# Rounding the key and query parts on GpSimd instead of ScalarE, from the third batch of cross attention on

## The chip, the cores and the metric

One core of one Trainium2 chip runs the whole program. The metric is device time in microseconds, the median of the runs of one kernel. The engines are TensorE (PE in the rows; its weight loads are PEld), VectorE (DVE), ScalarE (ACT), GpSimd (POOL) and SyncE (SP, whose queue SPq issues transfers).

## What is computed

Two decoder layers over a batch of 16 sequences of 128 tokens, model width 256, in six stages with a layer norm after each. The change touches one stage only, the second: cross attention of the first layer.

```python
q = split_heads(x @ Wq.T + bq)                 # 16 heads of 8 features
k = split_heads(ctx @ Wk.T + bk)
v = split_heads(ctx @ Wv.T + bv)
scores = einsum('bhqd,bhkd->bhqk', q, k) / sqrt(128)
out = einsum('bhqk,bhkd->bhqd', softmax(scores), v)
x = layernorm(x + out @ Wo.T + bo)
```

In the terms of the reference the 16 batches of 128 tokens are folded into 4 rows of 128 features by 256 positions for this stage; the kernel's batch `b` is one of 16 pieces of [128, 256].

## The kernel before, in words

The stages run one after another, each in a block of its own with its own semaphores: A self attention, B cross attention, C feed-forward with experts, D low-rank attention, E a recurrence, F a mixture of experts. Within a block every engine has its own program, and the programs meet only in semaphores. Each engine works through its program strictly in order.

**Stage B** (line 518 on). Queries and keys are needed with more precision than bf16 has, so each float32 value is written as three bf16 parts whose sum it is: part 0 is the value rounded, part 1 the rounded remainder, part 2 what then remains. A score matmul multiplies stacked parts (`QS`, `KS`, 48 rows of a head's 8 features, and two rows more for the negated row maximum), so that one bf16 matmul gives the precise score.

The stage is a software pipeline over rounds `r` from 0 to 18, written with `rounds` (line 581): rounds 0 to 2 unrolled, rounds 3 to 10 in a hardware loop over four rounds a pass, the rest unrolled. In round `r` four batches are in the works, interleaved over the 16 heads `h`:

- batch `r + 2`: its query and key projection (PE, h = 11, lines 723 and 724), then the splitting in three parts;
- batch `r`: its scores for the row maximum (PE line 758, into `m_ps`), reduced by DVE (line 836), and its values (PE line 805, ACT line 708);
- batch `r - 2`: its scores once more with the maximum taken off (PE line 749, into `s_ps`), exp on ACT (line 685), and the product with the values (`attend`, PE line 737);
- batch `r - 3`: the heads' outputs are copied, turned, normalised and projected (lines 780 to 800 on PE, 823 to 842 on DVE, 688 to 703 on ACT), and the residual row is added.

`m_ps` and `s_ps` have two buffers each. PE may begin line 758 for a head only when DVE has reduced the head before the last, and line 749 only when ACT has taken the exp of the head before the last. PE's own order puts line 749 ahead of line 758 in each head, and `attend` after heads 1, 5, 9 and 13.

**The splitting of batch b = r + 2** goes like this. ACT's `take_qk` (h = 12) copies both projections out of PSUM with their biases to `full` (lines 668 and 669, `qk_taken`), and rounds `full` to `part[:, 0]` (line 673, `part0`). POOL's `split` subtracts that from `full` into `rest` (line 644, `rest0`). ACT's `second_part` (h = 15) rounds `rest` to `part[:, 1]` (line 677, `part1`). POOL subtracts again into `part[:, 2]` (line 646, `part2`). SP's `stack` then sends the parts to a DRAM tensor (line 603, `parts_out`) and, when that has landed, back in the stacked layout by six transfers (lines 614 and 615); behind them in SP's order stand two transfers with the row maxima of the batch before (line 622). The stacked tensors are read two rounds after `take_qk`.

POOL's other work in a round is the copy of a context piece to `cin` (line 655) behind the split, and in rounds 0 to 2 memsets of `V` (lines 651 and 652). The diff leaves both alone.

**The end of a round on DVE.** After the last reduction, three small instructions split the 32 negated maxima of each partition in a bf16 part and a remainder: `high` (line 851, float32 to bf16), `pair[:, :, 0]` (line 853, bf16 to float32) and `pair[:, :, 1]` (line 854, a subtraction of two SBUF tensors). Then come the 16 reductions of the next round. Lines 851 and 853 are separated by a semaphore wait; 853 and 854 are not.

Of the kernel before, what the change touches and what calls it, by code (L numbers as in the profile page):

```python
# [22 lines left out]
ALU = mybir.AluOpType  # L23
# [3 lines left out]
P = 128  # L27
B = 16
D = 256
# [28 lines left out]
def reached(eng, sem, count):  # L58

    if not isinstance(count, int) or count > 0:  # L60
        eng.wait_ge(sem, count)
# [456 lines left out]
def cross_attention(nc, room, A, X, ident, eps):  # L518
# [24 lines left out]
    bq = room.sb("bq", [P, 1])  # L543
    full = room.sb("full", [P, 2, D])
    rest = room.sb("rest", [P, 2, D])
    part = room.sb("part", [P, 3, 2, D], BF16)
    cin = [room.sb(f"cin{j}", [P, D]) for j in range(2)]
    QS = [room.sb(f"QS{j}", [P, H, D], BF16) for j in range(R)]
# [21 lines left out]
    zero_ready, v_cleared, parts_out, zeroed, stacked, shifted = room.sems(  # L570
        "zero_ready v_cleared parts_out zeroed stacked shifted")
    cleared = [room.sem(f"cleared{j}") for j in range(R)]
    qk_made, qk_taken, v_made, v_ready = room.sems("qk_made qk_taken v_made v_ready")
    bq_ready, part0, part1, part2, rest0 = room.sems("bq_ready part0 part1 part2 rest0")
    m_made, max_ready = room.sems("m_made max_ready")
    high_ready, pair_ready, pair_turned, shift_ready = room.sems("high_ready pair_ready pair_turned shift_ready")
    s_made, p_ready, pv_done = room.sems("s_made p_ready pv_done")
    oT_copied, nat_made, inv_ready, o_ready = room.sems("oT_copied nat_made inv_ready o_ready")
    onT_made, onT_copied, y_made = room.sems("onT_made onT_copied y_made")

    def rounds(eng, work):

        for r in range(R - 1):
            work(r, r)
        with eng.Fori(R - 1, B - 2 * R, R) as r:
            for n in range(R):
                work(r + n, (R - 1 + n) % R)
        for r in range(B - R - 1, B + 3):  # L590
            work(r, r % R)

    def exists(b):
        return not isinstance(b, int) or 0 <= b < B

    with nc.Block() as block:
# [40 lines left out]
        @block.gpsimd  # L637
        def _(pool):
            nc.gpsimd.memset(zero[:], 0.0).then_inc(zero_ready, 1)

            def split(b):

                pool.wait_ge(part0, b + 1)
                nc.gpsimd.tensor_tensor(rest[:], full[:], part[:, 0], ALU.subtract).then_inc(rest0, 1)  # L644
                pool.wait_ge(part1, b + 1)
                nc.gpsimd.tensor_tensor(part[:, 2], rest[:], part[:, 1], ALU.subtract).then_inc(part2, 1)

            def work(r, j):
                if isinstance(r, int) and r < R - 1:
                    for n in (0, 1) if r == 0 else (r + 1,):  # L650
                        nc.gpsimd.memset(V[n][:, :, :, FD + 1:VW], 0.0)
                        nc.gpsimd.memset(V[n][:, :, :, FD:FD + 1], 1.0).then_inc(v_cleared, 1)
                if exists(r):
                    reached(pool, v_made, r - 1)
                    nc.gpsimd.tensor_copy(cin[j % 2][:], ctx[:, bass.ds(r * D, D)]).then_inc(cin_ready, 1)
                if exists(r + 2):
                    split(r + 2)

            split(0)
            split(1)  # L660
            rounds(pool, work)

        @block.scalar
        def _(act):
            def take_qk(b):
                act.wait_ge(qk_made, b + 1)
                reached(act, part2, b)
                nc.scalar.activation(full[:, 0], a_ps[:, 0], ACT.Identity, bias=bq[:], scale=SCALE)
                nc.scalar.activation(full[:, 1], a_ps[:, 1], ACT.Identity,
                                     bias=bias[:, 1:2]).then_inc(qk_taken, 1)  # L670
                act.wait_ge(qk_taken, b + 1)
                reached(act, parts_out, b * 16)
                nc.scalar.copy(part[:, 0], full[:]).then_inc(part0, 1)  # L673

            def second_part(b):
                act.wait_ge(rest0, b + 1)
                nc.scalar.copy(part[:, 1], rest[:]).then_inc(part1, 1)

            def work(r, j):
                for h in range(H):  # L680
                    if exists(r - 2):
                        act.wait_ge(s_made, (r - 2) * H + h + 1)
                        if h % HB == 0:
                            reached(act, pv_done, (r - 2) * (H // HB) + h // HB - 1)
                        nc.scalar.activation(pr[h % (2 * HB)][:], s_ps[h % 2][:], ACT.Exp).then_inc(p_ready, 1)  # L685
                    if h == 3 and exists(r - 3):
                        act.wait_ge(pv_done, H // HB * (r - 2))
                        nc.scalar.copy(oT[:, 2:4], o_ps[1][:]).then_inc(oT_copied, 1)
                    if h == 12 and exists(r + 2):
                        take_qk(r + 2)  # L690
                    if h == 15 and exists(r + 2):
                        second_part(r + 2)
                    if h == 4 and exists(r - 1):
                        act.wait_ge(pair_turned, r)
                        reached(act, shifted, 32 * (r - 1))
                        nc.scalar.copy(shift[:], a_ps[0:NPAR * H, 1]).then_inc(shift_ready, 1)
                    if h == 9 and exists(r - 3):
                        act.wait_ge(onT_made, r - 2)
                        nc.scalar.activation(onT[:], a_ps[:, 0], ACT.Identity,
                                             bias=bias[:, 2:3]).then_inc(onT_copied, 1)  # L700
                    if h == 11 and exists(r - 2):
                        act.wait_ge(pv_done, H // HB * (r - 2) + 2)
                        nc.scalar.copy(oT[:, 0:2], o_ps[0][:]).then_inc(oT_copied, 1)
                    if h == 14 and exists(r):
                        act.wait_ge(v_made, r + 1)
                        if isinstance(r, int) and r < R - 1:
                            act.wait_ge(v_cleared, r + 2)
                        nc.scalar.copy(V[j][:, :, :, 0:FD],
                                       b_ps[:].rearrange("p c (o e) -> p c o e", o=2)[:, :, 0].rearrange(
                                           "p c (h e) -> p c h e", h=H)).then_inc(v_ready, 1)  # L710

            nc.scalar.mul(bq[:], bias[:, 0:1], SCALE).then_inc(bq_ready, 1)
            act.wait_ge(bq_ready, 1)
            for b in range(2):
                take_qk(b)
                second_part(b)
            rounds(act, work)
            norm.scalar_part(act)

# [1769 lines left out]
def program(nc, A, out):  # L2489
    with ExitStack() as outer:  # L2490
# [16 lines left out]
        with ExitStack() as both:  # L2507
            for name in ("up", "down"):
                early[name] = Room(nc, both, "BC", banks).sb(name, A[f"f_{name}"].shape)
            run(cross_attention, "B")  # L2510
            run(ffn, "C")
# [23 lines left out]
```

## Time and profile before

| | us |
|---|---|
| median of 3 runs | 1811.43 (1806.76 to 1812.37) |
| the profiled execution | 1804.16 |
| its span, first to last instruction | 1802.4 |
| stage B, about | 591 to 925 of the span |

Busy shares of the whole span: PE 80%, DVE 63%, ACT 52%, POOL 43%. In the rows further down, times are from the start of the span. A row of a timeline reads: start, busy time, engine, line, operation, output <- inputs, shapes, count of instructions merged; in brackets the idle time of the engine before it and what ended it. A row of one source line reads: the least, the median and the largest duration in nanoseconds, then the first and the last start.

### The profile page before, as it was taken

Reading aid. Unit: us, or ns where it says so; the run is one execution under the profiler, and the core shown is the slowest. Engines: PE = TensorE matmul, PEld = TensorE weight load, DVE = VectorE, ACT = ScalarE, POOL = GpSimd, SP = SyncE. Lnnn points to the kernel's source line nnn. Section 1 sums busy time; section 2 is a strip of 40 time slices with the busy share of each in tenths; the row PEclk is TensorE's granted clock in tenths of the full one; section 3 lists DMA queues with packets and bytes.
Section 4 is the critical chain, followed back from the end, with each engine's and each line's share of the span. In section 5 each row is a group of like instructions: output and inputs, shape, how many; then the busy total and the mean of one; then the engine's idle time right before and its main releaser. Section 6 shows DMA issues by size and latency. Waiting matters only on the chain. (4 is left out here: it accounts for less than half of the span.)

```text
span 1802.4 us, 29777 instructions
## 1 busy us (share of the span) xinstructions
PE 1436.6 (80%) x9234; PEld 1126.2 (62%) x9234; DVE 1131.8 (63%) x2794; ACT 930.9 (52%) x2281; POOL 769.2 (43%) x636
## 2 busy tenths in 40 slices
PE   6789999999997279999877999978611288998881
PEld 5677888888886045555456766666510277787870
DVE  4556566665665577777537333465699676777774
ACT  4666666666665147777654233414344354444441
POOL 3545656656654121111000366522245105777771
PEclk9999999999999579999968899987855558999996
DMA  3111000000000332322141388631000437999995
GB/s 129 47 59 36 1 1 1 1 1 1 1 1 24 75 111 73 81 65 75 26 157 45 107 231 224 163 100 48 1 0 0 150 105 211 239 251 236 229 224 155
DMA packets 90894, 166.18 MB, mean 92 GB/s; under 512 B 11568, under 2 KB 64576, under 8 KB 88448
## 3 DMA queue, kind: packets, MB, share of 16 engines
q1 hardware_dynamic: 67664, 132.48, 24.0%
q0 software_dynamic: 22656, 31.76, 9.4%
q8 instruction: 72, 1.18, 0.3%
q14 instruction: 70, 0.57, 0.1%
q10 hardware_dynamic: 432, 0.20, 0.0%
HBM read 125.64 MB, written 38.23 MB: 91 GB/s over the span
## 5 line engine op out<-in xcount | busy, mean ns | idle before, releaser
L298 POOL TENSOR_TENSOR all_ctx<-all_ctx,A_sin 128x512 f32<-128x512 f32 x128 | 165.4, 1292 | 231.5 <-ACT all_ctx L328 231.5
L836 DVE TENSOR_REDUCE B_negmax<-bank 128x2 f32<-128x512 f32 x256 | 165.1, 687 | 54.4 <-PE bank L758 51.5
L685 ACT ACTIVATE B_pr<-bank 128x512 f32<-128x512 f32 x256 | 147.7, 602 | 63.9 <-PE bank L749 61.7
L327 ACT COPY all_ctx<-bank 64x512 f32<-64x512 f32 x128 | 74.8, 584 | 179.5 <-DVE A_qT L491 176.5
L2220 PE MATMUL bank<-F_t,F_w 128*128 128x128 f32 x1264 | 156.2, 277 | 0.1
L2220 PEld LDWEIGHTS bank<-F_t,F_w 128*128 128x128 f32 x1264 | 149.6, 194 | 0.6 <-issue 0.5
L2057 POOL DMA_INDIRECT acc<-all_ctx,F_index x79 | 126.4, 1600 | 46.1 <-issue 16.6
L758 PE MATMUL bank<-B_KS,B_QS 128*128 128x256 bf16 x512 | 104.3, 290 | 36.1 <-DVE B_negmax L836 21.7
L2050 POOL DMA_INDIRECT all_ctx<-rows,F_index x79 | 77.9, 986 | 93.4 <-DVE F_index L2335 69.6
L181 PE MATMUL bank<-A_xT_hi,A_wqk_hi 128*128 128x512 f32 x256 | 107.5, 420 | 11.2 <-DVE A_wqk_lo L460 11.2
L2123 ACT ACTIVATE F_t<-F_t 128x128 f32<-128x128 f32 x158 | 48.9, 309 | 114.3 <-DVE F_t L2377 113.1
L479 DVE RECIPROCAL A_inverse<-A_total 128x4 f32<-128x4 f32 x64 | 11.1, 173 | 151.0 <-ACT all_ctx L355 151.0
L749 PE MATMUL bank<-B_QS,B_KS 128*128 128x256 bf16 x512 | 98.3, 275 | 7.1 <-ACT B_pr L685 4.9
L644 POOL TENSOR_TENSOR B_rest<-B_full,B_part 128x512 f32<-128x512 f32 x16 | 18.5, 1156 | 197.8 <-ACT B_part L673 197.8
L183 PE MATMUL bank<-A_xT_hi,A_wqk_lo 128*128 128x512 f32 x256 | 101.9, 398 | 0.0
L182 PE MATMUL bank<-A_xT_lo,A_wqk_hi 128*128 128x512 f32 x256 | 101.6, 397 | 0.0
L355 ACT ACTIVATE all_ctx<-all_ctx,A_negmax 128x128 f32<-128x128 f32 x256 | 99.7, 393 | 3.0 <-DVE A_negmax L499 3.0
L481 DVE TENSOR_TENSOR all_ctx<-all_ctx,A_inverse 128x512 f32<-128x512 f32 x64 | 88.6, 1384 | 2.2
L2377 DVE TENSOR_SCALAR F_t<-bank,F_w 128x128 f32<-128x128 f32 x158 | 55.3, 350 | 52.0 <-PE bank L2220 50.5
L1084 POOL DMA_INDIRECT c_acc<-all_ctx,C_index x39 | 61.8, 1585 | 58.0 <-ACT all_ctx L1164 52.4
L300 POOL TENSOR_TENSOR A_kT<-A_kT,all_ctx 128x512 f32<-128x512 f32 x64 | 83.4, 1303 | 5.0
L758 PEld LDWEIGHTS bank<-B_KS,B_QS 128*128 128x128 bf16 x512 | 44.0, 100 | 64.6 <-DVE B_negmax L836 41.8
(401 smaller groups left out, 4210.9 us busy)
## 6 DMA issues: line engine op xcount, KB each, us to landing
F_w<-in_m_wb SPq DMA_DIRECT2D x79, 514.0 KB, 4.8
C_lines<-in_f_wb SPq DMA_DIRECT2D x18, 608.0 KB, 5.5
BC_up<-in_f_wb SPq DMA_DIRECT2D x14, 608.0 KB, 4.3
spread<-B_part SPq DMA_DIRECT2D x16, 384.0 KB, 2.8
c_acc<-C_zero SPq DMA_DIRECT2D x2, 2304.0 KB
BC_down<-in_f_wb SPq DMA_DIRECT2D x7, 608.0 KB, 5.4
all_ctx<-in_wqk SPq DMA_DIRECT2D x16, 256.0 KB, 3.2
F_w_all<-in_m_w SPq DMA_DIRECT2D x1, 4096.0 KB, 14.2
```

The costliest lines, as they stand in the source:

```text
L181: nc.tensor.matmul(out, s_hi, m_hi, start=start, stop=False)
L182: nc.tensor.matmul(out, s_hi, m_lo, start=False, stop=False)
L183: return nc.tensor.matmul(out, s_lo, m_hi, start=False, stop=stop)
L298: nc.gpsimd.tensor_tensor(to, to, sin[:, None, :].to_broadcast([P, BG, P]), ALU.mult).then_inc(turned[i], 1)
L355: e = nc.scalar.activation(s[:, b], s[:, b], ACT.Exp, bias=negmax[:, b:b + 1], accum_out=total[:, b:b + 1])
L481: nc.vector.tensor_tensor(s, s, inverse[:, :, None].to_broadcast([P, BG, P]), ALU.mult).then_inc(p_ready, 1)
L685: nc.scalar.activation(pr[h % (2 * HB)][:], s_ps[h % 2][:], ACT.Exp).then_inc(p_ready, 1)
L749: m = nc.tensor.matmul(s_ps[h % 2][:, c], KS[i][:, h, c * P:(c + 1) * P], QS[i][:, h], start=True, stop=True)
L758: m = nc.tensor.matmul(m_ps[h % 2][:, c], QS[j][:, h, c * P:(c + 1) * P], KS[j][:, h], start=True, stop=True)
L836: nc.vector.tensor_reduce(negmax[:, :, g], m_ps[g % 2][:], AX.X, ALU.max, negate=True).then_inc(max_ready, 1)
L2057: nc.gpsimd.indirect_dma_start(acc[i % 2], bass.IndirectOffsetOnAxis(index[:, i:i + 1], 0), y[i % RY][:, 0], None, compute_op=ALU.add).the ...
L2220: m = nc.tensor.matmul(up_ps[i % 2 * IC + ic][:, h * T:(h + 1) * T], w1[:, c, ic, h], xT[i % 2][:, c], start=(c == 0), stop=(c == KC - 1))
```

## The change

For batches 0 and 1 nothing changes. For batches 2 to 15, ACT's two rounding copies (lines 673 and 677) are dropped, and POOL does the same roundings as additions of a tensor of zeros, with the result written as bf16. POOL fills the zeros once, at the start of the stage. POOL's `split` now waits for `qk_taken` and for the earlier `parts_out` itself, and runs four instructions in a row, with a wait on its own semaphore between each two.

```diff
--- before.py
+++ after.py
@@ -543,6 +543,7 @@
     bq = room.sb("bq", [P, 1])
     full = room.sb("full", [P, 2, D])
     rest = room.sb("rest", [P, 2, D])
+    none = room.sb("none", [P, 2, D])
     part = room.sb("part", [P, 3, 2, D], BF16)
     cin = [room.sb(f"cin{j}", [P, D]) for j in range(2)]
     QS = [room.sb(f"QS{j}", [P, H, D], BF16) for j in range(R)]
@@ -571,12 +572,17 @@
         "zero_ready v_cleared parts_out zeroed stacked shifted")
     cleared = [room.sem(f"cleared{j}") for j in range(R)]
     qk_made, qk_taken, v_made, v_ready = room.sems("qk_made qk_taken v_made v_ready")
+    none_ready = room.sem("none_ready")
     bq_ready, part0, part1, part2, rest0 = room.sems("bq_ready part0 part1 part2 rest0")
     m_made, max_ready = room.sems("m_made max_ready")
     high_ready, pair_ready, pair_turned, shift_ready = room.sems("high_ready pair_ready pair_turned shift_ready")
     s_made, p_ready, pv_done = room.sems("s_made p_ready pv_done")
     oT_copied, nat_made, inv_ready, o_ready = room.sems("oT_copied nat_made inv_ready o_ready")
     onT_made, onT_copied, y_made = room.sems("onT_made onT_copied y_made")
+
+    def rounds_itself(b):
+
+        return isinstance(b, int) and b < 2
 
     def rounds(eng, work):
 
@@ -637,11 +643,20 @@
         @block.gpsimd
         def _(pool):
             nc.gpsimd.memset(zero[:], 0.0).then_inc(zero_ready, 1)
+            nc.gpsimd.memset(none[:], 0.0).then_inc(none_ready, 1)
+            pool.wait_ge(none_ready, 1)
 
             def split(b):
 
+                if not rounds_itself(b):
+                    pool.wait_ge(qk_taken, b + 1)
+                    reached(pool, parts_out, b * 16)
+                    nc.gpsimd.tensor_tensor(part[:, 0], full[:], none[:], ALU.add).then_inc(part0, 1)
                 pool.wait_ge(part0, b + 1)
                 nc.gpsimd.tensor_tensor(rest[:], full[:], part[:, 0], ALU.subtract).then_inc(rest0, 1)
+                if not rounds_itself(b):
+                    pool.wait_ge(rest0, b + 1)
+                    nc.gpsimd.tensor_tensor(part[:, 1], rest[:], none[:], ALU.add).then_inc(part1, 1)
                 pool.wait_ge(part1, b + 1)
                 nc.gpsimd.tensor_tensor(part[:, 2], rest[:], part[:, 1], ALU.subtract).then_inc(part2, 1)
 
@@ -668,9 +683,10 @@
                 nc.scalar.activation(full[:, 0], a_ps[:, 0], ACT.Identity, bias=bq[:], scale=SCALE)
                 nc.scalar.activation(full[:, 1], a_ps[:, 1], ACT.Identity,
                                      bias=bias[:, 1:2]).then_inc(qk_taken, 1)
-                act.wait_ge(qk_taken, b + 1)
-                reached(act, parts_out, b * 16)
-                nc.scalar.copy(part[:, 0], full[:]).then_inc(part0, 1)
+                if rounds_itself(b):
+                    act.wait_ge(qk_taken, b + 1)
+                    reached(act, parts_out, b * 16)
+                    nc.scalar.copy(part[:, 0], full[:]).then_inc(part0, 1)
 
             def second_part(b):
                 act.wait_ge(rest0, b + 1)
@@ -688,8 +704,6 @@
                         nc.scalar.copy(oT[:, 2:4], o_ps[1][:]).then_inc(oT_copied, 1)
                     if h == 12 and exists(r + 2):
                         take_qk(r + 2)
-                    if h == 15 and exists(r + 2):
-                        second_part(r + 2)
                     if h == 4 and exists(r - 1):
                         act.wait_ge(pair_turned, r)
                         reached(act, shifted, 32 * (r - 1))
```

## Rows read from the trace of the kernel before

**Rows 1.** Page, part 1: busy time of the engines over the whole span.

```profile
PE 1436.6 (80%) x9234; PEld 1126.2 (62%) x9234; DVE 1131.8 (63%) x2794; ACT 930.9 (52%) x2281; POOL 769.2 (43%) x636
```

**Rows 2.** Busy time in one round (start:end, length, PE, PEld, DVE, ACT, POOL, clock).

```profile
719.01:735.52 16.51, 15.79 (x152) 9.55 (x151) 12.70 (x28) 12.39 (x26) 2.66 (x3) 1.00 0.30 75
```

**Rows 3.** Timeline of POOL, from one round's splitting to the next.

```profile
719.01 1.16 POOL L644 TENSOR_TENSOR B_rest<-B_full,B_part 128x512 f32<-128x512 f32 x1 [12.76 <-ACT B_part L673]
721.26 1.16 POOL L646 TENSOR_TENSOR B_part<-B_rest,B_part 128x512 bf16<-128x512 f32 x1 [1.09 <-ACT B_part L677]
722.36 0.40 POOL L655 COPY B_cin<-all_ctx 128x256 f32 x1
...
735.52 1.16 POOL L644 TENSOR_TENSOR B_rest<-B_full,B_part 128x512 f32<-128x512 f32 x1 [12.76 <-ACT B_part L673]
```

**Rows 4.** Timeline of ACT around the same splitting.

```profile
717.72 0.48 ACT L669 ACTIVATE B_full<-bank,all_xbias 128x256 f32<-128x256 f32 x1
718.31 0.62 ACT L673 CAST B_part<-B_full 128x512 bf16<-128x512 f32 x1
...
720.54 0.64 ACT L677 CAST B_part<-B_rest 128x512 bf16<-128x512 f32 x1
...
722.70 1.25 ACT L685 ACTIVATE B_pr<-bank 128x512 f32<-128x512 f32 x2 [0.54 <-PE bank L749]
```

**Rows 5.** Timeline of DVE at the end of the same round.

```profile
719.52 1.30 DVE L836 TENSOR_REDUCE B_negmax<-bank 128x2 f32<-128x512 f32 x2 [0.43 <-PE bank L758]
720.86 0.18 DVE L851 CAST B_high<-B_negmax 128x32 bf16<-128x32 f32 x1
721.07 0.18 DVE L853 CAST B_pair<-B_high 128x32 f32<-128x32 bf16 x1
721.16 0.18 DVE L854 TENSOR_TENSOR B_pair<-B_negmax,B_high 128x32 f32<-128x32 f32 x1
721.45 1.29 DVE L836 TENSOR_REDUCE B_negmax<-bank 128x2 f32<-128x512 f32 x2
722.92 0.69 DVE L836 TENSOR_REDUCE B_negmax<-bank 128x2 f32<-128x512 f32 x1 [0.18 <-PE bank L758]
```

**Rows 6.** Timeline of PE in the same stretch.

```profile
721.27 1.07 PE L737 MATMUL bank<-B_pr,B_V 128*32 128x256 f32 x16
...
722.50 0.38 PE L758 MATMUL bank<-B_KS,B_QS 128*128 128x256 bf16 x2
...
725.41 0.85 PE L780 MATMUL bank<-all_ident,B_oT 128*128 128x128 f32 x6 [0.69 <-ACT B_shift L696]
```

**Rows 7.** Stage D: one DVE line by source, then timelines of POOL and DVE.

```profile
L127 DVE TENSOR_SCALAR B_all_moments<-B_moments x16: 170/171/173, 684.7 to 918.7; 128x6 f32 x8, 128x6 f32<-128x6 f32 x8
L127 DVE TENSOR_SCALAR D_all_moments<-D_moments x16: 170/486/649, 1237.5 to 1289.6; 128x6 f32<-128x6 f32 x8, 128x6 f32 x8
...
1273.45 1.40 POOL L1589 TENSOR_TENSOR D_xb<-all_X,all_r_bo 128x256 f32<-128x256 f32 x2
...
1273.71 0.49 DVE L127 TENSOR_SCALAR D_all_moments<-D_moments 128x6 f32 x1
```

**Rows 8.** Timelines of POOL and DVE at the end of round 0.

```profile
642.66 0.15 POOL L652 MEMSET B_V<- 128x32 f32 x1
...
641.70 1.14 DVE L851 CAST B_high<-B_negmax 128x32 bf16<-128x32 f32 x1
```

**Rows 9.** POOL on two float32 operands: one line of stage E, two pieces of stage A.

```profile
L1766 POOL TENSOR_TENSOR E_enter<-E_ex,E_v x8: 1171/1176/1182, 1314.1 to 1395.8; 128x512 f32<-128x512 f32 x8
...
305.48 1.29 POOL L298 TENSOR_TENSOR all_ctx<-all_ctx,A_sin 128x512 f32<-128x512 f32 x1 [3.03 <-ACT all_ctx L328]
306.85 1.28 POOL L300 TENSOR_TENSOR A_qT<-A_qT,all_ctx 128x512 f32<-128x512 f32 x1
```

**Rows 10.** SP's queue: the last transfer of a round, and its median landing time.

```profile
728.94 1.20 SPq L622 DMA_DIRECT2D B_QS<-B_shift  x2
...
B_QS<-B_shift SPq DMA_DIRECT2D x32, 8.0 KB, 3.3
```

## The prediction

> **What bounds the kernel now.** I read the page's first part, then the busy times of one round, then the timelines of the engines over one round end. Over the whole span no engine is full [rows 1], and ACT, which the change relieves, is half idle; that says little, since only stage B is touched. One round of stage B lasts 16.51 us, from one L644 to the next, and in it PE is busy 15.79 us, DVE 12.70 and ACT 12.39 [rows 2, 3]. The reader is to see that PE is the engine with least room, so a change pays only where PE waits. POOL is busy 2.66 us in 16.51 [rows 2], which looks like room to take work. What the busy share hides is where in the round POOL's new work falls.
>
> At the end of a round DVE has no room: two reductions begin at 719.52, then L851, L853 and L854 and the next round's first two reductions follow without a gap, to 722.74, and its idle time before the next one is 0.18 us, for PE [rows 5]. PE's L758 at 722.50 needs the reduction that began at 721.45 [rows 5, 6].
>
> **What is removed.** ACT loses 0.62 us (L673) and 0.64 us (L677) per batch [rows 4], for 14 batches (2 to 15). The first stands ahead of an exp that PE's head 15 waits for, the second ahead of the next round's first exp. But PE runs a product of 16 matmuls from 721.27 to 722.3 in any case [rows 6], and the next exp after it, at 722.70, has waited 0.54 us for PE, not for ACT [rows 4]. DVE's unbroken stretch lies beside all of it, so no round can gain more than the 0.43 and 0.18 us of idle DVE at its two ends [rows 5]. I take 0.1 us a round; the bounds are 0 and 0.6.
>
> **What is added, and where it lies.** POOL now does four instructions in a row instead of two with pauses. The first can begin when L669 ends (717.72 + 0.48 = 718.20) plus the 0.08 us by which L644 follows L673 now (718.31 + 0.62 = 718.93 to 719.01) [rows 3, 4]: 718.28. The trace has no float32 plus float32 to bf16 on POOL. Nearest are L1766, with the same shape and separate output, at 1.18 us, and the in-place L298 and L300 at 1.29 and 1.28; the outputs of L644 and L646, float32 and bf16, cost the same 1.16 [rows 3, 9]. I take 1.18, since the new additions have an output of their own, and keep 1.29 as a bound. Between two instructions with a wait on POOL's own semaphore lie 0.08 us (305.48 + 1.29 to 306.85) [rows 9]. So part 0 runs 718.28 to 719.46, rest 719.54 to 720.70, part 1 720.78 to 721.96, part 2 722.04 to 723.20, and the copy of L655 behind it to about 723.5.
>
> DVE's three small instructions want to run from 720.86 to 721.34 [rows 5]. Now POOL is idle there, from 719.01 + 1.16 = 720.17 to 721.26 [rows 3]. After the change it is busy throughout.
>
> **Why that matters.** Rows of this trace show that such instructions stop while POOL is in an elementwise operation. L127, a float32 operation on 6 elements, takes 171 ns in all 16 executions of stage B, and 486 ns at the median in stage D, where POOL runs beside it [rows 7]. In the one shown, it starts at 1273.71, inside the first of two POOL instructions of 0.70 us each (to 1274.15), and ends at 1274.20: 0.05 us after POOL's. It also got in between two POOL instructions that follow each other directly. L851 itself, 0.18 us elsewhere, took 1.14 in round 0, where it started at 641.70 while POOL ran through a chain of its own, and ended at 642.84, 0.03 us after POOL's memset of 642.66 [rows 8]. So DVE waits for the whole rest of POOL's instruction, not for a share of bandwidth.
>
> The sum for a round: L851 starts 0.08 us into part 1 and ends at 721.96 + 0.05 = 722.01. L853 follows 0.03 us later as now (721.04 to 721.07) [rows 5], a tie with part 2 at 722.04. Whichever is first, L853 or the L854 behind it waits for part 2, to 723.20 + 0.05, and L854 ends 0.09 after L853, at 723.34 instead of 721.34: 2.0 us late. If the copy of L655 also comes between, it is 2.4. The next reduction comes 2.0 late; it ends at 724.10 instead of 722.10, PE's L758 starts at 724.15 instead of 722.50 [rows 5, 6]: 1.65 us, the 0.35 of slack taken off. What is late next: the second exp of the round stands behind L758 in PE's order, then ACT's copies, then the PE transposes at 725.41, which already wait 0.69 us for ACT [rows 6]; that wait moves with the rest and absorbs nothing.
>
> The Trainium skill (SBUF — State Buffer, Who interferes with whom) says that VectorE in a two-port mode, or with two SBUF inputs, and GpSimd lock a shared port pair for the whole instruction. The same page has the loser of a descriptor stall resume about 115 ns after the other's end, where the row above has 0.05 us; by that figure two waits a round would make the sum 12 x 2 x 0.065 = 1.6 us larger, an estimate. I stay with the row.
>
> **How often.** The splitting falls at the ends of rounds 0 to 13. In rounds 2 to 13, twelve of them, exps and reductions interleave as shown: 12 x 1.65 = 19.8. In round 0 there is no exp to hold up `take_qk`, and DVE still has reductions and a clearing of tensors ahead of L851; POOL no longer waits for ACT in between, so I take its four instructions (4.9 us) to be through by then, and L851 loses the wait of 1.14 - 0.18 = 0.96 us that it has now [rows 8], and since DVE sets the pace of round 1 this is a gain of about 1 us. Round 1 gives back a part of that or gains as much, -0.7 to +1.2; I take 0. ACT: 12 x -0.1 = -1.2.
>
> **At no cost.** The memset of zeros at the start stands ahead of POOL's wait for batch 0's first rounding, which needs two projections by PE and three ACT instructions first. SP: part 2 ends at 723.20 instead of 722.42 [rows 3], so its eight transfers move by 0.8 us; the last are issued by 728.94 + 1.20 = 730.14, land 3.3 us after issue, at 733.4 [rows 10], and PE reads them at the next round's end, behind the L644 of 735.52 [rows 3]: over 2 us of cover, and the round gets longer as well. L655's copy moves by 0.8 us and is read eleven heads later. The new waits on POOL hold up only L655; ACT loses its own.
>
> **The sum.** 19.8 - 1.0 - 1.2 = +17.6 us, say 18. The profiled execution takes 1804.16 (span 1802.4 and 1.8 around it), so it would take 1822. The median of the runs is 1811.43, 7.3 higher; the same 18 give 1829.
>
> **Rivals.**
> 1. *L851 slips ahead of part 1.* The margin is 0.08 us. If an addition takes 1.29 [rows 9], part 1 begins at 720.89, after L851 started. Then only L853 waits, for part 1, and L854 fits behind it before part 2: the pair ends about 0.95 us late, 0.6 on PE. 12 x 0.6 - 2.2 = +5: 1816. The Trainium skill (same page and section) has this as its rule, that issue order decides who blocks; by that, the three hundredths count. For it: the small margin. Against: L1766 is the nearer row.
> 2. *ACT is what holds the round end, and DVE isn't stopped.* Its place is head 15's L749, its price the 1.26 us of ACT per batch; it decides if L851 to L854 are held for less than the 0.35 us of slack. Twelve rounds of 0.1 to 0.6 and round 0 give -2 to -8: 1803 to 1809. For it: in the code PE's heads 14 and 15 need exps that stand behind ACT's copies. Against: [rows 7, 8].
> 3. *The additions are much dearer, or the copy comes between.* 2.4 to 2.6 us late, 2.05 to 2.25 on PE: 12 x 2.15 - 2.2 = +24: 1835.
> 4. *The change doesn't do what it says.* The diff's test is true for batches 0 and 1 alone, so I give this nothing.
>
> **How the numbers follow.** My sum 0.55, rival 1 0.22, rival 2 0.13, rival 3 0.10. About 0.3%, 5.4 us, can be told from no change. Slower: my sum, rival 3 and about half of rival 1, 0.76; same: the other half of rival 1 and most of rival 2, 0.20; faster 0.04. The range goes from between rivals 1 and 2 (1813) to rival 3 with the spread of the runs (1838); my sum's own range is 1824 to 1834.
>
> **What would show it.** Right: L851 at about 1.1 us instead of 0.18, L853 or L854 over 1 us in rounds 2 to 13, a round of about 18.1 us, idle PE before L758 ended by DVE. POOL busy about 5 us a round. Wrong: L851 to L854 at 0.18 and a round of 16.5 (rival 2), or L851 at 0.18 and L853 long (rival 1). If the stops are there and the round is not longer, the step from DVE to PE fails.

## The result, and the profile after

The changed kernel takes 1813.9 us at the median of 18 runs, the kernel before 1808.09 at that of 20: a ratio of 1.0033 with a 95% interval of 1.0017 to 1.0049, or 3 to 9 us. (Two more runs of the changed kernel took 2469 and 3077 us, in a slow state of the chip, and are not in these numbers.) It is slower by about 6 us, a third of what was forecast, and close to the +5 us of rival 1.

The loss lies in stage B. From ScalarE's first copy of the stage to GpSimd's first memset of stage C the profiled executions show 925.48 - 593.32 = 332.16 us before and 936.84 - 595.79 = 341.05 after: 8.9 us more.

```profile
593.32 0.47 ACT L668 ACTIVATE B_full<-bank,B_bq 128x256 f32<-128x256 f32 x1 [1.97 <-PE bank L724]
925.48 0.31 POOL L1092 MEMSET C_zero<- 128x256 f32 x1 [70.17 <-POOLq L91]
...
595.79 0.47 ACT L683 ACTIVATE B_full<-bank,B_bq 128x256 f32<-128x256 f32 x1 [1.97 <-PE bank L738]
936.84 0.31 POOL L1106 MEMSET C_zero<- 128x256 f32 x1 [70.11 <-POOLq L91]
```

The spans of these two executions differ by 12.8 us; 2.5 of them lie ahead of stage B and 1.4 behind it, where the diff changes nothing. The stage's start varies as much without a reason in the diffs: from 591.7 to 596.0 us over the twelve traces here.

One round of the hardware loop, by the windows view (start:end, length, then busy time of PE, PEld, DVE, ACT, POOL), answers to [rows 2]:

```profile
723.27:740.50 17.23, 15.84 (x158) 9.54 (x154) 13.61 (x28) 11.46 (x24) 5.19 (x5) 1.00 0.29 72
```

ACT's busy time fell from 12.39 to 11.46 us, POOL's rose from 2.66 to 5.19, and DVE's rose by 0.91 though the diff touches no DVE instruction. PE's hardly changed (15.79 to 15.84), so nearly all of the 0.72 us by which the round grew is time in which PE stood idle.

The timelines of POOL, DVE and PE at that round's end show where. They answer to [rows 3, 5, 6]; lines 851, 853 and 854 of before are 865, 867 and 868 now, 758 is 772, 836 is 850.

```profile
723.27 1.27 POOL L654 TENSOR_TENSOR B_part<-B_full,B_none 128x512 bf16<-128x512 f32 x1 [11.80 <-ACT B_full L684]
724.62 1.15 POOL L656 TENSOR_TENSOR B_rest<-B_full,B_part 128x512 f32<-128x512 f32 x1
725.85 1.28 POOL L659 TENSOR_TENSOR B_part<-B_rest,B_none 128x512 bf16<-128x512 f32 x1
727.21 1.15 POOL L661 TENSOR_TENSOR B_part<-B_rest,B_part 128x512 bf16<-128x512 f32 x1
...
725.76 0.18 DVE L865 CAST B_high<-B_negmax 128x32 bf16<-128x32 f32 x1
725.97 1.20 DVE L867 CAST B_pair<-B_high 128x32 f32<-128x32 bf16 x1
727.09 0.18 DVE L868 TENSOR_TENSOR B_pair<-B_negmax,B_high 128x32 f32<-128x32 f32 x1
727.37 1.29 DVE L850 TENSOR_REDUCE B_negmax<-bank 128x2 f32<-128x512 f32 x2
...
728.12 0.39 PE L772 MATMUL bank<-B_KS,B_QS 128*128 128x256 bf16 x2 [0.55 <-DVE B_negmax L850]
...
731.03 1.06 PE L794 MATMUL bank<-all_ident,B_oT 128*128 128x128 f32 x8 [0.69 <-ACT B_shift L710]
```

Line 865 starts at 725.76, 0.09 us ahead of POOL's second addition, and runs free. Line 867 starts inside that addition and ends at 727.17, 0.04 us after the addition's end at 727.13. Line 868 still gets in: it starts 0.12 us before the third part. So one of the three waits, and the next reduction starts 1.61 us after line 865 (727.37 - 725.76) instead of the 0.59 of before: 1.02 us late. PE's line 772 then waits for it. The wait of 0.69 us before PE's transposes is the same as in [rows 6]: it moved along and absorbed nothing.

The wait is there at the end of every round from 2 to 13. Line 867's row by source has its least, median and largest duration in ns; by the timeline the four free ones are rounds 0, 1, 14 and 15:

```profile
L867 DVE CAST B_pair<-B_high x16: 181/1170/1217, 644.5 to 896.6; 128x32 f32<-128x32 bf16 x16
```

### The profile page after: what moved, and what is told of

Same layout as the page of the kernel before. It is cut to its first block and busy times, and to the rows that moved or that the text cites. A ratio compares the mean times of both kernels' runs of the same rounds, so it can differ in the third digit from the quotient of the medians.

```text
span 1815.2 us, 29779 instructions
## 1 busy us (share of the span) xinstructions
PE 1444.9 (80%) x9234; PEld 1135.7 (63%) x9234; DVE 1142.0 (63%) x2794; ACT 915.6 (50%) x2253; POOL 805.4 (44%) x665
## 3 DMA queue, kind: packets, MB, share of 16 engines
q8 instruction: 72, 1.18, 0.3%
## 5 line engine op out<-in xcount | busy, mean ns | idle before, releaser
L654 POOL TENSOR_TENSOR B_part<-B_full,B_none 128x512 bf16<-128x512 f32 x14 | 17.8, 1269 | 180.0 <-ACT B_full L684 180.0
```

## The experiments

The theory after the result: DVE's three small instructions wait for the whole rest of the POOL instruction in progress; how many of them wait depends on whether POOL's second addition starts before or after line 865, and here it starts after it by 0.09 us. Rivals: the loss comes from the third part being later (and the transfers behind it), from the amount of POOL's work, or ScalarE's relief hides something.

This table has what was measured. "Stage B" is taken between the two instructions named above, in the profiled execution; a single execution has no interval, and where the ratio is missing the kernel ran once.

| run | round in the loop, us | stage B, us | ratio to before (95%) |
|---|---|---|---|
| before | 16.51 | 332.2 | |
| changed | 17.23 | 341.1 | 1.0033 (1.0017 to 1.0049) |
| wait for the pair | 16.49 to 17.54 | 337.5 | 1.0029 (1.0014 to 1.0045) |
| no rounding | 16.50 | 330.3 | 0.9990 (0.9973 to 1.0007) |
| second rounding only | 17.70 | 346.0 | 1.0088 (1.0058 to 1.0119) |
| bf16 zeros | 17.05 or 18.18 | 350.1 | 1.0082 (1.0050 to 1.0114) |
| first rounding only | 16.50 | 332.8 | 1.0004 (0.9988 to 1.0020) |
| offset zeros | 18.04 | 348.3 | one execution |
| wait and order | 16.50 | 334.3 | 1.0004 (0.9987 to 1.0020) |
| before, order alone | 16.51 | 333.2 | 1.0005 (0.9990 to 1.0021) |
| shifted zeros | 18.05 | 348.4 | one execution |
| zeros in rows of 257 | 17.08 | 342.0 | one execution |

**Second rounding only.** ScalarE keeps the first rounding; the diff against the changed kernel:

```diff
-                if not rounds_itself(b):
-                    pool.wait_ge(qk_taken, b + 1)
-                    reached(pool, parts_out, b * 16)
-                    nc.gpsimd.tensor_tensor(part[:, 0], full[:], none[:], ALU.add).then_inc(part0, 1)
...
-                if rounds_itself(b):
-                    act.wait_ge(qk_taken, b + 1)
-                    reached(act, parts_out, b * 16)
-                    nc.scalar.copy(part[:, 0], full[:]).then_inc(part0, 1)
+                act.wait_ge(qk_taken, b + 1)
+                reached(act, parts_out, b * 16)
+                nc.scalar.copy(part[:, 0], full[:]).then_inc(part0, 1)
```

> ScalarE keeps the first rounding, GpSimd does only the second. GpSimd then has less work than in the changed kernel and ends the third part about 0.6 us earlier, but its second addition starts about 0.6 us ahead of line 865. Theory 1: line 865 waits for that addition (0.6 to 0.8 us instead of 0.18) and line 867 or 868 for the third part (over 1.1 us); the three end about 1.5 us late, PE's line 772 about 1.2 us, a round takes 17.6 to 17.8 us, and the time is 11 to 15 us above the kernel before: worse than moving both roundings. Theory 2 (the later third part): less late than in the changed kernel, a round of at most 16.9 us, the time at most 4 us above the kernel before.

Timelines of POOL and DVE of that run, one round end:

```profile
704.14 1.16 POOL L652 TENSOR_TENSOR B_rest<-B_full,B_part 128x512 f32<-128x512 f32 x1 [13.59 <-ACT B_part L684]
705.37 1.27 POOL L655 TENSOR_TENSOR B_part<-B_rest,B_none 128x512 bf16<-128x512 f32 x1
706.72 1.19 POOL L657 TENSOR_TENSOR B_part<-B_rest,B_part 128x512 bf16<-128x512 f32 x1
...
705.99 0.69 DVE L860 CAST B_high<-B_negmax 128x32 bf16<-128x32 f32 x1
706.72 0.18 DVE L862 CAST B_pair<-B_high 128x32 f32<-128x32 bf16 x1
706.81 1.15 DVE L863 TENSOR_TENSOR B_pair<-B_negmax,B_high 128x32 f32<-128x32 f32 x1
```

Here the addition starts 0.62 us ahead of the first small instruction. That one waits to 706.68, the addition's end being 706.64; the second ties with the third part at 706.72 and gets in; the third instruction, a subtraction of two SBUF tensors, waits for the third part (to 707.91). All three as expected, the round of 17.70 included; the time, by the ratio 16 us above before (10 to 22), is a little over the 11 to 15 expected. Less work on POOL costs more, so it is not the amount, and the third part ends earlier than in the changed kernel (1.92 us after the start of the first small instruction, where it was 2.60), so it is not its lateness.

**First rounding only.** ScalarE keeps the second:

```diff
-                if not rounds_itself(b):
-                    pool.wait_ge(rest0, b + 1)
-                    nc.gpsimd.tensor_tensor(part[:, 1], rest[:], none[:], ALU.add).then_inc(part1, 1)
...
+                    if h == 15 and exists(r + 2):
+                        second_part(r + 2)
```

> GpSimd does only the first rounding, ScalarE keeps the second: the same number of GpSimd instructions as with the second alone (17.70 us a round there), at other places in the round. Theory 1 (only the position against lines 865 to 868 counts): the subtraction ends about when line 865 starts, the pause for ScalarE's rounding covers lines 865 to 868, so they take 0.18 to 0.3 us each, a round takes 16.5 to 16.7 us, the time 0 to 3 us above the kernel before. Theory 2 (the amount of GpSimd work or the lateness of the third part counts): about as the second alone, 17.7 us a round, 12 us or more above the kernel before.

```profile
718.77 1.15 POOL L656 TENSOR_TENSOR B_rest<-B_full,B_part 128x512 f32<-128x512 f32 x1
720.66 1.16 POOL L658 TENSOR_TENSOR B_part<-B_rest,B_part 128x512 bf16<-128x512 f32 x1 [0.73 <-ACT B_part L690]
...
719.91 0.18 DVE L864 CAST B_high<-B_negmax 128x32 bf16<-128x32 f32 x1
720.12 0.18 DVE L866 CAST B_pair<-B_high 128x32 f32<-128x32 bf16 x1
```

The subtraction ends at 719.92, 0.01 us after line 864 has started, POOL pauses for ScalarE, and DVE's small instructions fall in the pause. A round of 16.50 us, no difference to before. The same number of POOL instructions as in the run above, 1.2 us a round apart: their place counts.

**No rounding.** From batch 2 on neither engine rounds, and POOL subtracts the parts of an earlier batch:

```diff
-                    nc.gpsimd.tensor_tensor(part[:, 0], full[:], none[:], ALU.add).then_inc(part0, 1)
...
-                    nc.gpsimd.tensor_tensor(part[:, 1], rest[:], none[:], ALU.add).then_inc(part1, 1)
```

> Leaves out both roundings from batch 2 on (GpSimd subtracts the parts of an earlier batch), so that neither ScalarE nor GpSimd does them. Theory 1: GpSimd's two subtractions are over before line 865 starts, no wait, a round takes 16.4 to 16.5 us; the relief of ScalarE alone is worth 0 to 0.1 us a round, 0 to 3 us in all below the kernel before. Rival (ScalarE holds the round end, and the relief is real): a round loses most of the 1.26 us, 15.3 to 15.8 us, and the time is 8 to 15 us below the kernel before.

```profile
702.41:718.91 16.50, 15.65 (x152) 9.63 (x150) 12.81 (x28) 11.46 (x24) 2.66 (x4) 1.00 0.30 75
```

ACT is relieved by 0.93 us of busy time a round with nothing put in its place, and the round goes from 16.51 to 16.50. ScalarE's relief is worth 0.01 us a round. (Line 865 takes 0.28 us in these rounds, beside POOL's copy, 0.1 longer than before; the run with wait and order below has all three at 0.18 and 16.50 us too, so this hides no gain.) In the whole the interval holds no change.

**Wait for the pair.** The one wait that should undo the collision:

```diff
                 if not rounds_itself(b):
                     pool.wait_ge(rest0, b + 1)
+                    pool.wait_ge(pair_ready, b - 1)
                     nc.gpsimd.tensor_tensor(part[:, 1], rest[:], none[:], ALU.add).then_inc(part1, 1)
```

> The changed kernel, but GpSimd starts its second addition only when the vector engine has finished the round's three small instructions (lines 865 to 868). Theory 1 (the loss is the vector engine waiting for the GpSimd instruction in progress): lines 865, 867 and 868 take 0.18 us each in rounds 2 to 13, a round takes 16.4 to 16.5 us instead of 17.23, and the time is 0 to 3 us below the kernel before. Theory 2 (the loss is the later third part, and the transfers behind it): the third part comes another 0.6 us later than in the changed kernel, so a round stays at 17.2 us or more and the time 7 us or more above the kernel before.

DVE's three took 0.18 us each in rounds 2 to 13, as theory 1 has it, and several rounds were 16.50 us. But others were up to 17.54, and the time stayed 5 us above before: theory 1 was right on the collision and wrong on the time. The waits view of this run from 690 to 850 us, about ten rounds, has what took its place (engine, line, releaser: total us, times, longest):

```profile
PEld bank L764 <- DMA B_QS<-B_shift: 4.3, 6, 1.2
```

and the same stretch of the kernel before, the changed kernel, in that order:

```profile
PEld bank L749 <- DMA B_QS<-B_shift: 0.6, 1, 0.6
```

```profile
PEld bank L763 <- DMA B_QS<-B_shift: 1.0, 1, 1.0
```

The third part ends later by the wait, SyncE's transfers of the row maxima stand behind the transfers of the parts, and PE's weight loads wait for them six times in these ten rounds. The largest share of the loss, though, lies ahead of the loop: from the end of round 1 to that of round 2 this run takes 18.89 us, before 15.14, and PE waits there for the same transfer:

```profile
659.76 0.61 PE L764 MATMUL bank<-B_QS,B_KS 128*128 128x256 bf16 x2 [4.08 <-DMA B_QS<-B_shift]
```

TensorE's granted clock also fell in that stretch, to a mean of 0.82 where before has 1.00. The landing time of the row maxima has this spread over the run (least, median, largest, us); the kernel before has 1.8, 3.3 and 6.2, so they don't land later after their issue, they are issued later:

```profile
DMA to landing us min/median/max: 2.1/2.7/6.2
```

The next runs tried that reading.

**Wait and order**, and **before, order alone**. SyncE sends the row maxima ahead of the stacked parts' six transfers; in the first of the two with the wait above and bf16 zeros (which shorten each addition by 0.1 us), in the second in the kernel before:

```diff
-                sp.wait_ge(parts_out, 16 * (b + 1))
+
+            def stack_in(b, j):
+                sp.wait_ge(parts_out, 16 * (b + 1))
...
+                if exists(r + 1) and not (isinstance(r, int) and r == 0):
+                    stack_in(r + 1, (j + 1) % R)
                 if exists(r + 2):
                     stack(r + 2, (j + 2) % R)
```

> GpSimd waits for the vector engine's three small instructions ahead of its second addition, the zeros are bf16, and SyncE sends the row maxima ahead of the six transfers of the stacked parts instead of behind them. Theory: the rounds of over 16.5 us that were left in the run with the wait alone came from the row maxima landing after PE wanted them; with them sent first every round takes 16.50 us and the time is 1 to 3 us below the kernel before. Rival: the stacked parts themselves come late (their transfers now start up to 2.5 us later than before), and rounds stay at 16.5 to 17.5 us, 3 to 5 us above the kernel before.

> The kernel before with only SyncE's order changed, as a control: in its trace PE waited for the row maxima in one round only (0.6 us). Expected 0 to 1 us below the kernel before, and a round of 16.50 us; if the order alone were worth 3 us or more, the gain of the run with wait and order is the order's.

With the wait and the order every round of the loop is 16.50 us, and no wait of PE for a transfer is left in it: the rounds of over 16.5 did come from the row maxima (the shorter zeros can have a share of 0.1 us in it). The time is not below before, though, but level (1.0004). Rounds 2 and 3, ahead of the loop's steady course, took 17.20 and 17.72 us, where before had 15.14 and 16.77, and PE's timeline names the stacked parts:

```profile
656.11 0.59 PE L778 MATMUL bank<-B_KS,B_QS 128*128 128x256 bf16 x2 [3.03 <-DMA B_QS<-spread]
672.02 0.39 PE L778 MATMUL bank<-B_KS,B_QS 128*128 128x256 bf16 x2 [1.35 <-DMA B_QS<-spread]
```

So the rival was right for the first rounds, and the theory for the rest. In the first of the two rounds the wait is not all: TensorE's granted clock averaged 0.90 there, against 1.00 before, and of the 2.06 us that the round grew 1.65 are busy time of PE (14.44 against 12.79). The order alone, in the kernel before, changes nothing that can be measured in the time; in its trace PE waits 1.59 and 1.28 us for the stacked parts in the same two rounds, so part of these waits comes with the order. No version here beats the kernel before.

**bf16 zeros.**

```diff
-    none = room.sb("none", [P, 2, D])
+    none = room.sb("none", [P, 2, D], BF16)
```

> The changed kernel with the tensor of zeros in bf16. If the second operand's size sets the price, the additions take 1.16 us as the subtractions do, and the second one starts within 0.02 us of line 865: either line 865 comes first still, and line 867 waits 1.05 to 1.1 us, a round of 17.1 us, time 5 us above the kernel before; or the addition comes first, line 865 and one more wait, about 2.0 us late, a round of 18.1 us, time 18 us above the kernel before, as the prediction had it. If the operand's size has no part in the price, the additions stay at 1.27 us and the round at 17.23.

The additions take 1.16 us, and the second starts so near to line 865 that both outcomes occur in one execution, in two rounds that follow each other:

```profile
709.07 0.18 DVE L865 CAST B_high<-B_negmax 128x32 bf16<-128x32 f32 x1
709.28 1.03 DVE L867 CAST B_pair<-B_high 128x32 f32<-128x32 bf16 x1
710.23 0.18 DVE L868 TENSOR_TENSOR B_pair<-B_negmax,B_high 128x32 f32<-128x32 f32 x1
...
726.13 1.18 DVE L865 CAST B_high<-B_negmax 128x32 bf16<-128x32 f32 x1
727.34 0.18 DVE L867 CAST B_pair<-B_high 128x32 f32<-128x32 bf16 x1
727.44 1.15 DVE L868 TENSOR_TENSOR B_pair<-B_negmax,B_high 128x32 f32<-128x32 f32 x1
```

One wait in the first and a round of 17.06 us; two waits in the second, 1.97 us late, and a round of 18.17. Three rounds of the twelve went the first way, nine the second. POOL's two additions became 0.1 us shorter, and the kernel 9 us slower than the changed one (1.0082 against 1.0033).

**Offset, shifted and split zeros.** What sets the price of the addition: float32 zeros in rows of 257 from the second element on (the two halves start 4 and 8 bytes later), one run that starts one element later (both halves 4 bytes later), and rows of 257 from the first element on (the second half alone, 4 bytes later).

```diff
-    none = room.sb("none", [P, 2, D])
+    none_ = room.sb("none", [P, 2, D + 1])
+    none = none_[:, :, 1:D + 1]
```

```diff
+    none_ = room.sb("none", [P, 2 * D + 1])
+    none = none_[:, 1:].rearrange("p (i d) -> p i d", i=2)
```

```diff
+    none_ = room.sb("none", [P, 2, D + 1])
+    none = none_[:, :, 0:D]
```

> The changed kernel with the float32 zeros read out of rows of 257 elements from the second on, so that the second operand is no longer one run of 512 and no longer aligned with the first. If layout or alignment makes the 1.27 us (stage E's line with rows of 129 takes 1.18), the additions take about 1.18 us and rounds alternate between about 17.1 and 18.2 us. If it is the two float32 operands with a bf16 output, they stay at 1.27 us and the round at 17.23 us.

> The changed kernel with the zeros as one run of 512 that starts one element (4 bytes) later in its tensor. If the start of the second operand sets the price, the additions take about 1.09 us as in the run with offset rows, line 865 and one more line wait, and a round takes 18.0 us. If it is the rows of 257, they stay at 1.27 us and the round at 17.23 us.

> The changed kernel with the zeros in rows of 257 from the first element on, so that the first row starts where it did and the second is 4 bytes further. If the start of the operand sets the price, the additions lie between (about 1.18 us, one row in two displaced) and rounds alternate or wait once; if the rows of 257 set it, 1.09 us and 18.0 us a round; if neither, 1.27 and 17.23 us.

The first addition by source, in the changed kernel and in the three runs in turn:

```profile
L654 POOL TENSOR_TENSOR B_part<-B_full,B_none x14: 1261/1270/1274, 636.6 to 860.9; 128x512 bf16<-128x512 f32 x14
```

```profile
L655 POOL TENSOR_TENSOR B_part<-B_full,B_none x14: 1086/1090/1092, 635.9 to 866.9; 128x512 bf16<-128x512 f32 x14
```

```profile
L655 POOL TENSOR_TENSOR B_part<-B_full,B_none x14: 1087/1091/1093, 636.6 to 868.2; 128x512 bf16<-128x512 f32 x14
```

```profile
L655 POOL TENSOR_TENSOR B_part<-B_full,B_none x14: 1173/1184/1188, 633.6 to 858.2; 128x512 bf16<-128x512 f32 x14
```

The price goes with the start of the second operand: both halves moved 1.09 us, one half 1.18, none 1.27. The first and the last of the three have the same tensors and differ in that start alone, so there it is shown. Against the changed kernel the tensors allocated after the zeros can have moved by a few bytes too; the first subtraction, which reads one of them, kept its price (1.153 to 1.155 us), so nothing points to them, but they weren't held still. The first expectation had 1.18 and alternating rounds, and missed: at 1.09 us the second addition starts clearly ahead of line 865 and each round has two waits, 18.04 us. In the last run, at the 1.18 us that the prediction had taken, the eight round ends of the loop (rounds 3 to 10) have one wait, and the rounds take 17.07 to 17.09 us; rounds 2 and 11 to 13, which are unrolled, have two waits and up to 18.16 us.

## Why the prediction was wrong

**The mechanism** that the sum rests on was right and is shown: DVE's small instructions stop while a POOL instruction runs, resume 0.04 to 0.05 us after it, and the delay reaches PE through the reduction and line 758 (772 now). Both outcomes that the prediction weighed occur on the chip, one wait at 17.05 to 17.25 us a round and two at 17.70 to 18.18. With the offset zeros the second addition starts 0.08 us ahead of the first small instruction, as the sum had it, and the round is 18.04 us, 1.53 longer than before: close to the sum's 1.65. The size of two waits was right; that there would be two was not.

**The step that failed** is "L851 starts 0.08 us into part 1". It stood on two terms, both too small. "I take 1.18" for an addition: it measured 1.270, near the 1.29 kept as a bound; how the two operands lie to each other counts, and the prediction chose its row by the output instead. L1766, the row it chose, reads one operand from the second element of rows of 129. And the start, "0.08 us" after ScalarE: 722.64 + 0.48 = 723.12 to 723.27 is 0.15; POOL now passes two waits there where L644 passed one, which may be why: the runs with the first rounding only and with no rounding also have two and show 0.16 to 0.17, the run with the second only has one and shows 0.08, but in it another instruction of ScalarE releases POOL. Together 0.16 us, twice the margin. So part 1 starts 0.09 us after line 865, and rival 1 took the place of the sum: one wait, 1.02 us late instead of 2.0. That its +5 us comes so near to the measured 6 is in part luck: it has 0.6 us a round, where 0.67 were measured, but also takes off 1.2 us for ScalarE that did not come and has nothing for round 1. The start alone would have been enough in most rounds: with the price at 1.18 the run with rows of 257 still shows one wait in the loop.

**PE's share.** 0.35 us of slack was taken off; 1.02 late and 0.72 a round leave 0.30. From the end of round 2 to that of round 14 the profiled executions show 880.37 - 674.10 = 206.27 us against 869.27 - 671.06 = 198.21: 8.06 us in twelve rounds.

**Round 0** gave what was forecast, about 1 us: line 865 takes 0.18 there instead of 1.14, and from it to the next round's line 865 there are 12.97 us instead of 14.22. **Round 1**, taken as 0 between -0.7 and +1.2, was outside: 16.81 us to the next instead of 15.14, +1.67. Lines 865 and 868 both wait there, and PE's line 772 stands 1.99 us for DVE:

```profile
644.32 0.18 DVE L865 CAST B_high<-B_negmax 128x32 bf16<-128x32 f32 x1
657.29 0.62 DVE L865 CAST B_high<-B_negmax 128x32 bf16<-128x32 f32 x1
658.04 1.26 DVE L868 TENSOR_TENSOR B_pair<-B_negmax,B_high 128x32 f32<-128x32 f32 x1
660.15 0.39 PE L772 MATMUL bank<-B_KS,B_QS 128*128 128x256 bf16 x2 [1.99 <-DVE B_negmax L850]
```

But PE had stood 1.89 us in that stretch before, for ScalarE. What differs more is TensorE's granted clock (the share of full speed that the chip allowed it), the third number from the end in the windows view, here of the changed kernel, of before and of the run with the second rounding only:

```profile
657.29:674.10 16.81, 14.31 (x122) 8.06 (x121) 12.24 (x19) 10.38 (x22) 6.50 (x8) 0.90 0.29 73
655.92:671.06 15.14, 12.79 (x121) 7.44 (x120) 10.64 (x20) 12.83 (x25) 3.36 (x5) 1.00 0.32 81
654.80:670.65 15.85, 13.15 (x122) 7.57 (x122) 12.42 (x19) 11.23 (x24) 5.13 (x7) 1.00 0.29 78
```

After PE had stood, the clock was at 0.50, the lower of its two levels (1.2 GHz), from about 661.2 to 664.6 us, and PE's busy time grew by 1.52 of the 1.67 us. In the third run PE stood 2.04 us there for DVE, the clock stayed up, and the stretch took 15.85 us. So most of the 1.67 is the clock's, on which the prediction has no word; why it fell in one run and not in the other stays open. With round 0 and the 0.41 us by which the stage's two ends are longer that makes 8.06 - 1.25 + 1.67 + 0.41 = 8.89, the 8.9 us of the profiled execution.

**ScalarE's relief**, taken as 0.1 us a round, is 0.01: the round without any rounding shows it. Rival 2 falls with the same run, and with the waits of line 867.

**At no cost** held for the changed kernel: PE waited for a transfer in one round of the loop, as before. But "over 2 us of cover" took the median of 3.3 us for the landing of two transfers. By the trace of the kernel before, one of the two in that round landed 2.4 us after its issue and the other 5.8, so not before 728.94 + 5.8 = 734.74, and the cover against the L644 of 735.52 was 0.8 us at most. The run with the wait, where the third part starts 1.6 us later than before, counted from the first small instruction (711.39 - 709.40 against 721.26 - 720.86), lost it.

## What to carry to other kernels

Before moving work to GpSimd, place its instructions in time against VectorE's small copies, casts and two-input SBUF operations: a 0.18 us instruction on the critical path can take 1.2 us. Not the length of the chain on GpSimd decides but where each of its instructions starts: three in a row made rounds of 17.70 us, four made 17.23. Where the outcome depends on which of two instructions starts first, by a margin smaller than the price's uncertainty, it is two cases with a chance each, and a faster instruction can make the kernel slower. A relief is worth only what the engine relieved keeps others waiting, and a median landing time of several transfers says little on the last of them. Where a stretch is longer than the waits explain, read the granted clock in it.

## What was not expected of the hardware

A float32 addition of 128x512 on GpSimd takes 1.27 us as the operands lay in the changed kernel, 1.18 with half of the second moved by 4 bytes, and 1.09 with all of it moved. The instructions [rows 9] with 1.28 and 1.18 us would fit that, but their addresses weren't tried. Where an instruction of GpSimd and one of VectorE start within 0.02 us of each other, the order differed from round to round within one execution, and rounds of 17.05 and 18.18 us came of it. Of two stands of PE of almost the same length, 1.99 us in the changed kernel and 2.04 in the run with the second rounding only, one was followed by 3.4 us at the lower clock and the other by none.
